# Cross-attention in two halves of tokens: a softmax in two groups with a running maximum, and the first key projections inside the last head pass

## The edit

- The last head pass does four of the eight key units (channels 0 to 511 of tokens 0 to 511), where the other passes project. The load of the key weights is issued ahead of the last pass's turns.
- The output products of the last pass go over four banks in place of two, and the layernorm of the first four sequences is done in pairs between them.
- The order behind it is: four query units for tokens 0 to 511, scores of sequences 0 to 3, four key units and four query units for tokens 512 to 1,023, scores of sequences 4 to 7.
- The softmax takes a maximum of sequences 0 to 3, shifts, exponentials and sums of these; then the maximum of 4 to 7, joined with the first, and the same for these. A factor `x_c` = exp(first maximum - joint maximum) corrects the first sum and the weights of the first group. The 128 x 2048 tiles are folded by halves (1024, 512, 256, 128) in place of one reduction over a strided view.
- TensorE no longer sums two of the exponentials. For five of the eight value units the bias is put into the bank by ScalarE in place of a matmul with one row of ones.

```diff
--- before.py
+++ after.py
...
-LN_GROUPS = [[(0, 4), (4, 4)], [(0, 2), (2, 2), (4, 2), (6, 2)], [(0, 2), (2, 2), (4, 2), (6, 2)]]
-PE_SUMS = 2
+LN_GROUPS = [[(0, 2), (2, 2), (4, 2), (6, 2)], [(0, 2), (2, 2), (4, 2), (6, 2)], [(0, 2), (2, 2), (4, 2), (6, 2)]]
+K2_TILES = (1, 2, 3, 4)
+UNITS = 24
...
-        x_sum = arena[:, 16384:16384 + 2048]
+        x_sum = w_area[:, 0:XH * P]
         k2_t = late[:, 3072:3072 + KC * T].rearrange("p (a b) -> p a b", b=T)
         att_t = late[:, XH * P:XH * P + 2 * D].rearrange("p (s n) -> p s n", s=2)
-        x_m = small[:, 128:256]
-        x_r = small[:, 256:384]
-        x_part = small[:, 384:512]
+        bias_v = late[:, 3072 + KC * T:3072 + KC * T + D]
+        x_m = [late[:, 7680:7808], late[:, 7808:7936]]
+        x_s = [late[:, 7936:8064], late[:, 8064:8192]]
+        x_r = [small[:, 128:256], small[:, 256:384]]
+        x_c = small[:, 384:512]
...
-            if p == LAST:
-                return (product_ps[3], pv_ps)[u % 2]
...
+        def turn_y_bank(b):
+
+            return banks[3 + b % 2] if b < BPH else banks[3]
+
         def turn2_bank(layer, b):
 
-            return banks[5 + b % 2] if layer == 0 else banks[5]
+            if layer == 1:
+                return banks[5]
+            return banks[5 + b % 2] if b < BPH else banks[3]
+
+        def proj2_bank(i):
+
+            if i < BPH:
+                return product_bank(f"G{KC * K2_TILES[i]}")
+            return banks[i % 3]
...
-            first_phase(NKV - 1)
-
             sp.wait_ge(w_ready, NT * NKV)
             sp.dma_start(wk2[:, :, :], t["wk2"]).then_inc(k2_in, 16)
+            first_phase(NKV - 1)
             sp.wait_ge(wo_ready, QPK * NKV)
             sp.dma_start(wq2[:, :, :], t["wq2"]).then_inc(q2_in, 16)
+            sp.wait_ge(group_done, GROUPS * 2 * NKV)
+            sp.dma_start(bias_v, t["bias_v"].partition_broadcast(P)).then_inc(params_in, 16)
             sp.wait_ge(out_done, OUTS * 2 * NKV)
             sp.dma_start(wv2[:, :, :], t["wv2"]).then_inc(v2_in, 16)
-            sp.wait_ge(proj2_done, 24)
+            sp.wait_ge(proj2_done, UNITS)
...
-            for first, count in LN_GROUPS[0]:
-                inverse_deviation(0, first, count)
+            add_part(LAST, 3)
+            inverse_deviation(0, 0, 2)
+            add_part(LAST, 7)
+            inverse_deviation(0, 2, 2)
+            add_part(LAST, 11)
+            add_part(LAST, 15)
+            inverse_deviation(0, 4, 2)
+            inverse_deviation(0, 6, 2)
...
+            def copy_k2(i):
+
+                n, half = i % KC, i // (2 * KC)
+                act.wait_ge(proj2_done, i + 1)
+                nc.scalar.activation(k2_t[:, n, half * HALF:(half + 1) * HALF], proj2_bank(i), ACT.Identity,
+                                     bias=bias_qk[:, 4 + n:5 + n]).then_inc(proj2_copied, 1)
...
+                    elif c in K2_TILES:
+                        copy_k2(K2_TILES.index(c))
...
+            def seed_bias(b):
+
+                i = 4 * KC + b
+                wait(act, proj2_copied, i - 2)
+                nc.scalar.activation(proj2_bank(i), bias_v, ACT.Copy).then_inc(bias_seeded, 1)
+
+            def copy_v2(b):
+
+                i = 4 * KC + b
+                act.wait_ge(proj2_done, i + 1)
+                nc.scalar.activation(v2[:, b, :], proj2_bank(i), ACT.Copy).then_inc(proj2_copied, 1)
+
+            copy_y(0)
+            copy_y(1)
+            scale_out(LAST, 3)
+            copy_y(2)
+            copy_y(3)
+            scale_out(LAST, 7)
+            scale_out(LAST, 11)
+            copy_x_t(0, 0, x2_t)
+            copy_x_t(0, 1, x2_t)
+            scale_out(LAST, 15)
+            copy_x_t(0, 2, x2_t)
+            copy_x_t(0, 3, x2_t)
+            wait(act, part_added, QPK * 2 * NKV)
+            for n in range(KC):
+                copy_y(BPH + n)
+                copy_q2(KC + n)
             for b in range(BPH):
                 copy_scores2(b)
-            for i in range(4):
-                copy_q2(i, 1)
-            for b in range(BPH, NB):
-                copy_scores2(b)
-            def copy_v2(b):
-                copy_proj2(16 + b, v2[:, b, :])
-
+            act.wait_ge(params_in, 64)
+            for b in range(BPH):
+                copy_x_t(0, BPH + b, x2_t)
+                copy_k2(2 * KC + b)
+                if b > 1:
+                    exps2(b - 2)
+            copy_q2(12)
+            exps2(2)
+            copy_q2(13)
+            exps2(3)
+            copy_q2(14)
+            copy_q2(15)
+            for b in range(BPH):
+                copy_scores2(BPH + b)
             copy_v2(0)
-            exps2(0)
+            seed_bias(3)
+            act.wait_ge(apart2_ready, 1)
+            nc.scalar.activation(x_c, x_c, ACT.Exp, scale=XSCALE).then_inc(factor2_ready, 1)
+            exps2(4)
             copy_v2(1)
-            exps2(1)
-            exps2(2)
-            copy_v2(2)
-            exps2(3)
-            exps2(4)
-            copy_v2(3)
+            seed_bias(4)
             exps2(5)
             exps2(6)
-            copy_v2(4)
+            copy_v2(2)
+            seed_bias(5)
             exps2(7)
-            for b in range(5, NB):
+            for b in range(3, NB):
                 copy_v2(b)
+                if b + 3 < NB:
+                    seed_bias(b + 3)
...
-            for first, count in LN_GROUPS[0]:
+            add_out(LAST, 0)
+            add_out(LAST, 1)
+            layernorm_stats(0, 0, 2, y_ready)
+            add_out(LAST, 2)
+            add_out(LAST, 4)
+            layernorm_apply(0, 0, 2)
+            layernorm_stats(0, 2, 2, y_ready)
+            add_out(LAST, 5)
+            add_out(LAST, 6)
+            layernorm_apply(0, 2, 2)
+            for u in (8, 9, 10, 12, 13, 14):
+                add_out(LAST, u)
+            for first, count in LN_GROUPS[0][2:]:
                 layernorm_stats(0, first, count, y_ready)
                 layernorm_apply(0, first, count)
 
-
-            for b in range(1, NB):
-                dve.wait_ge(scores2_copied, b + 1)
-                wait(dve, scores2_maxed, b - 1)
-                nc.vector.tensor_tensor(x_max, xs[:, SLOT[b], :], xs[:, SLOT[0], :] if b == 1 else x_max,
-                                        ALU.max).then_inc(scores2_maxed, 1)
-            dve.wait_ge(scores2_maxed, NB - 1)
-            nc.vector.tensor_reduce(x_m, x_max.rearrange("p (g q) -> p q g", q=P), AX.X, ALU.max).then_inc(max2_ready, 1)
-            dve.wait_ge(max2_ready, 1)
...
-            for b in range(NB):
-                shift(b)
-                if b >= PE_SUMS + 2:
-                    add_exps(b - 1)
-            dve.wait_ge(part_summed, 1)
-            nc.vector.tensor_reduce(x_part, banks[7].rearrange("p (g q) -> p q g", q=P), AX.X, ALU.add).then_inc(sum2_folded, 1)
-            add_exps(NB - 1)
-            dve.wait_ge(summed2, NB - 1 - PE_SUMS)
-            nc.vector.tensor_reduce(x_r, x_sum.rearrange("p (g q) -> p q g", q=P), AX.X, ALU.add).then_inc(sum2_folded, 1)
-            dve.wait_ge(sum2_folded, 2)
-            nc.vector.tensor_tensor(x_r, x_r, x_part, ALU.add).then_inc(sum2_folded, 1)
-            dve.wait_ge(sum2_folded, 3)
-            nc.vector.reciprocal(x_r, x_r).then_inc(sum2_folded, 1)
-            dve.wait_ge(sum2_folded, 4)
+            def fold(v, op, dst):
+
+                for n in (1024, 512, 256):
+                    step(nc.vector.tensor_tensor(v[:, 0:n], v[:, 0:n], v[:, n:2 * n], op))
+                step(nc.vector.tensor_tensor(dst, v[:, 0:P], v[:, P:2 * P], op))
+
+            def maximum2(h):
+
+                first = BPH * h
+                for b in range(first + 1, first + BPH):
+                    dve.wait_ge(scores2_copied, b + 1)
+                    step(nc.vector.tensor_tensor(x_max, xs[:, SLOT[b], :], xs[:, SLOT[first], :] if b == first + 1 else x_max,
+                                                 ALU.max))
+                fold(x_max, ALU.max, x_m[h])
+
+            def shift(h):
+                for b in range(BPH * h, BPH * (h + 1)):
+                    nc.vector.tensor_tensor(by_group(xs[:, SLOT[b], :]), by_group(xs[:, SLOT[b], :]), over_groups(x_m[h]),
+                                            ALU.subtract).then_inc(shifted2, 1)
+
+            def add_exps(h):
+
+                first = BPH * h
+                for b in range(first + 1, first + BPH):
+                    dve.wait_ge(exp2_done, b + 1)
+                    step(nc.vector.tensor_tensor(x_sum, xs[:, SLOT[b], :], xs[:, SLOT[first], :] if b == first + 1 else x_sum,
+                                                 ALU.add))
+                fold(x_sum, ALU.add, x_s[h])
+
+            maximum2(0)
+            shift(0)
+            add_exps(0)
+            maximum2(1)
+            step(nc.vector.tensor_tensor(x_m[1], x_m[1], x_m[0], ALU.max))
+            nc.vector.tensor_tensor(x_c, x_m[0], x_m[1], ALU.subtract).then_inc(apart2_ready, 1)
+            shift(1)
+            dve.wait_ge(factor2_ready, 1)
```

(255 more changed lines are left out.)

## What the kernel has to compute

```
x = layernorm(x + self_attention(x))          # dequantised 4-bit weights, rotary embedding, causal

Q, K, V = proj(x, Wq, bq), proj(ctx, Wk, bk), proj(ctx, Wv, bv)   # each (8*16, 128, 32)
scores = einsum('bqd,bkd->bqk', Q, K) / sqrt(32)                  # (128, 128, 128)
attn = softmax(scores, axis=0)                                    # over the 128 (sequence, head) pairs
x = layernorm(x + rearranged(einsum('bqk,bkd->bqd', attn, V)))

x = layernorm(x + feed_forward(x))            # main product, gates, top 2 of 8 experts, LoRA
```

## Baseline

| | |
|---|---|
| time, median of 3 runs | 711.3 us (708.06 to 711.74) |
| profiled execution | 712.35 us, its span 710.6 us |
| busy, share of the span | TensorE (PE) 92%, VectorE (DVE) 78%, ScalarE (ACT) 65%, GpSimd (POOL) 59% |
| granted TensorE clock, mean | 0.98 of full speed |

### Profiler output for the unedited kernel

How to read it: one execution, slowest core, us unless ns; L and a number is a source line. 1 busy time by engine, 2 the same in 40 slices (tenths; PEclk the granted TensorE clock), 3 DMA queues, 4 the chain that set the end, 5 groups by cost and what they waited for, 6 DMA issues and landing times. The chain is left out here.

```text
span 710.6 us, 10958 instructions
## 1 busy us (share of the span) xinstructions
PE 652.4 (92%) x3298; PEld 450.0 (63%) x3298; DVE 557.7 (78%) x866; ACT 460.2 (65%) x1260; POOL 419.3 (59%) x366
## 2 busy tenths in 40 slices
PE   6588989999999999999999999988999889958994
PEld 4366767867778778777787787754454443346551
DVE  5967978988999999999999999864440369998446
ACT  5377959879779788797897987975332546322000
POOL 1468699889989989988989989852120000012002
PEclk9789999999999999999999999999999999999997
DMA  6574831442441351252243222230010000020003
GB/s 212 167 208 110 251 82 44 125 114 49 116 125 45 92 156 46 71 159 54 46 147 99 52 72 78 50 129 0 5 55 1 1 1 1 0 93 1 1 1 118
DMA packets 29469, 56.46 MB, mean 79 GB/s; under 512 B 4705, under 2 KB 4961, under 8 KB 28898
## 3 DMA queue, kind: packets, MB, share of 16 engines
q1 hardware_dynamic: 29410, 55.76, 27.5%
HBM read 32.67 MB, written 2.10 MB: 49 GB/s over the span
## 5 line engine op out<-in xcount | busy, mean ns | idle before, releaser
L1034 DVE SCALAR_TENSOR_TENSOR arena<-ps,arena 128x512 f32<-128x512 f32 x288 | 212.9, 746 | 16.7 <-PE ps L1382 4.7
L1382 PE MATMUL ps<-x_hi,w_sb 128*128 128x512 f32 x384 | 174.9, 455 | 16.9 <-DVE arena L1034 8.2
L1062 DVE SCALAR_TENSOR_TENSOR y<-ps,arena,y 128x512 f32<-128x512 f32 x192 | 138.9, 745 | 23.6 <-PE ps L1441 19.4
L1382 PE MATMUL ps<-x_lo,w_sb 128*128 128x512 f32 x384 | 154.2, 401 | 0.0
L1441 PE MATMUL ps<-heads_hi,wo_sb 128*128 128x512 f32 x256 | 110.6, 432 | 3.8 <-DVE y L1062 2.4
L754 ACT ACTIVATE arena<-ps,small 128x128 f32<-128x128 f32 x256 | 90.6, 377 | 36.2 <-DVE small L1040 36.2
L587 POOL TENSOR_TENSOR arena<-arena,consts 128x512 f32<-128x512 f32 x75 | 96.7, 1289 | 22.6 <-DMA arena<-arena 21.2
L581 POOL TENSOR_TENSOR arena<-arena,consts 128x512 f32<-128x512 f32 x75 | 96.8, 1291 | 22.2 <-DVE arena L1034 22.1
L1382 PEld LDWEIGHTS ps<-x_hi,w_sb 128*128 128x128 f32 x384 | 74.1, 193 | 51.4 <-issue 11.4
L605 POOL TENSOR_TENSOR y<-arena,y 128x512 f32<-128x512 f32 x64 | 82.4, 1288 | 39.4 <-ACT arena L795 37.3
L708 POOL TENSOR_SCALAR var_eps<-mean_var 128x2 f32<-128x2 f32 (+1 forms) x10 | 6.5, 647 | 166.0 <-DVE mean_var L1181 166.0
(11 more groups left out here) (124 smaller groups left out, 961.0 us busy)
## 6 DMA issues: line engine op xcount, KB each, us to landing
arena<-arena SPq DMA_DIRECT2D x160, 128.0 KB, 2.3
arena<-in_qkv SPq DMA_DIRECT2D x48, 256.0 KB, 4.1
arena<-in_o SPq DMA_DIRECT2D x32, 256.0 KB, 3.8
arena<-in_x_t SPq DMA_DIRECT2D x8, 256.0 KB, 3.4
y<-in_x SPq DMA_DIRECT2D x4, 512.0 KB, 4.3
arena<-in_ctx_t SPq DMA_DIRECT2D x4, 512.0 KB, 6.6
out<-y SPq DMA_DIRECT2D x8, 256.0 KB, 2.2
arena<-in_wk SPq DMA_DIRECT2D x1, 1024.0 KB, 5.0
```

Of the source, the lines that this page charges most:

```text
L1034: nc.vector.scalar_tensor_tensor(acc, group_bank(p, KC * c + g), scale_of(p // 2, c, g), acc, ALU.mult, ALU.add).then_inc(dve_scaled, 1)
L1062: nc.vector.scalar_tensor_tensor(dst, by_tile(out_bank(p, u)), out_scale_of(p // 2, u), dst, ALU.mult, ALU.add).then_inc(out_added, 1)
L1382: mm = nc.tensor.matmul(group_bank(p, u), w_sb[:, c, g, :], part[:, g, half * HALF:(half + 1) * HALF], start=(k == 0), stop=(k == 1))
```

## Expected

The stretch from the last head pass to the first weighing was taken as bound by TensorE up to 570 us, then by VectorE; 711.3 - 4 (earlier second scores) - 14 (softmax) = 693 us, range 685 to 703.

## On the chip

Faster: a run takes 1.3% less time than it did.

The changed kernel takes 701.35 us (median of 4 runs, 701.25 to 701.42) against 711.52 us (4 runs, 708.06 to 711.90) of the kernel before: ratio 0.9867, 95% interval 0.984 to 0.9894, so 10.2 us or 1.3% faster. The spans of the two profiled executions are 699.6 and 710.6 us.

What follows compares the result with a forecast made beforehand.

Steps and rivals of the forecast that it cites:

- the main term: Softmax, first copy of the second score group to first weighing: about 35 us remain of 49.5 us, 14 us saved.
- the term for the stages ahead of it: Last head pass up to the second group of scores: that group starts some 4 us earlier, net.
- TensorE in the same stage: Value matmuls from the third score copy on: ten of eighty disappear, 30 us remain, about a tie with VectorE.
- Hidden work in the last head pass: Four moved key units, 13.8 us: about 6.4 us fit into TensorE's gaps, so the pass grows by about 7.4 us.
- Output products behind the pass: Behind the last pass: 13.8 us of units leave; layernorm interleaved with output products on four banks gives back about 2 us.
- The rival: ScalarE's fixed order makes projection copies wait for shifts; first group's ten operations return to the path: 716 us; slower, chance 0.04.
- The price put on it, 23 us: Softmax: first group's ten VectorE operations of 2.29 us back on the path, 693 + 23 = 716 us.

## Review

### Why the prediction was right, and which terms were off

The prediction was 693 us, with a range of 685 to 703, and 701.35 us were measured. The direction was right, and so was the main term; the term for the stages ahead of it had the wrong sign, and the time stayed inside the range, near its upper end, only because the range was wide enough for that.

**Main cause, the softmax in two groups: right.** The forecast was that the first four sequences' large VectorE operations run while TensorE does eight projection units, and that from the first copy of the second score group to the first weighing some 35 us remain of 49.5 us. The traces show 34.6 us: 14.9 us saved, 14 forecast. That the overlap carries the gain was shown by undoing it alone: with the first group's shifts, exponentials and sums held back until all scores were copied, the kernel took 727.5 us, a ratio of 1.024 (1.0183 to 1.0297) to the kernel before, where the changed kernel has 0.9867. That stage then took 62.1 us, of which 9.0 us are waits that this order of work adds; without them it would still be longer than the 49.5 us before. So without the overlap the two groups are a loss. On VectorE the 14.9 us are made up as follows: shifts and sums 13.3 us less (29.4 to 16.1), one maximum 2.5 us less, the folds by halves 1.8 us less, against 2.7 us more for the second copy and small operations.

**TensorE in the same stage: a tie, as forecast.** The forecast was that the value matmuls, ten fewer, take 30 us and just about tie with VectorE. They took 31.3 us, and the first product with weighed scores came 0.15 us behind them. In the kernel before, TensorE's work in this stage, 44.4 us without a wait, ended 1.8 us before that product. So by these rows the overlap on VectorE alone would not have given the whole gain: the two sums taken off TensorE (7.1 us) and the five bias matmuls (5.3 us) stood in front of the same product, and with them TensorE would have ended some 12 us later. That is an estimate from the spacing of these matmuls in the trace before; no run put them back, so how the gain is shared between the two engines' savings is not shown.

**Slips in the main term's working.** The listed operations of the 49.5 us (seven maxima, five sums, eight shifts, two reductions) come to 53 us: three of the seven maxima ran beside the projections already, so that seven large operations of the first group (four shifts, three sums) newly lie there, not ten. And the terms for what remains add up to 34.8 us, not to the 37.6 from which an overlap is then taken. The result, about 35 us, stands on the terms without that step.

**Hidden work in the last head pass: off in size.** The forecast was that 6.4 of the 13.8 us of the four key units fit into gaps of the pass, so that it grows by 7.4 us. The step that failed is that estimate of the gaps, read from TensorE's busy time and its overlaps. The waits of TensorE that the trace of the kernel before shows in the pass come to under 5 us, and they stand at given links of a chain (scores, maximum, exponentials, normalisation, turn, product with the values). A unit put ahead of such a link delays the links behind it: the third score product started 12.9 us into the pass in place of 8.0. Measured: the pass grew from 25.8 to 37.4 us, 11.7 us. The Trainium skill ("TensorE: Matmul & The Clock Gate", Part 2, Step-by-step: what each phase is for) says that matmuls stay in program order on TensorE, only weight loads being pulled ahead; the trace agrees: the eight matmuls of the unit that starts at 470.87 all come ahead of the second score product, which starts at 474.30, with no matmul of either among the other's.

**Output products behind the pass: wrong in sign.** The forecast was that the layernorm between the output products, on four banks, gives back about 2 us beyond the 13.8 us of units that left this part. Measured, the part behind the pass became 8.3 us shorter, not 13.8: 5.5 us were lost there. Before, the units had filled TensorE's waits for VectorE's additions (it was busy for 41.48 of 43.02 us); with them gone the waits are open, and the layernorm's operations, which VectorE does between two of these additions, stretch one of them to 3.10 us. Behind it six matmuls took 3.29 us, at a granted clock of 0.50, where six took 1.39 us at 1.00. With the units put back behind the pass, between the output products, the same four units cost 8.5 us there, against 10.5 us in the pass, and the way to the second scores was 2 us shorter (110.9 and 111.2 us against 113.0 and 113.3); timed side by side the kernel took 695.87 us against 698.57 us, with intervals of the ratios that overlap. So the move of the units into the pass contributes nothing to the gain; by the traces the kernel would be about 2 us shorter with them between the output products. The remaining 1.3 to 1.6 us by which this stretch is still longer than before were not taken apart, and neither the layernorm's new place nor the four banks was undone alone.

Together: +0.6 us ahead of the pass, +11.7 - 8.3 us in the two terms above, -14.9 us in the softmax, -0.1 us behind it: -11.0 us between the spans. The forecast had -4 and -14; its own terms for the first (7.4 - 13.8 - 2) add up to -8.4, and it does not say why it took -4. Measured is +3.4.

**The rival did not come.** The forecast named ScalarE's fixed order as the way to a slower kernel, if the copies of the projections had to wait for the shifts. The exponentials of the first group stand between those copies, at 1.9 us each within units of 3.44 us, and TensorE's eight units run from 544.83 to 573.63 us without a wait between them. The price put on it, 23 us, was near: with the first group's work held back, the stage grew by 27.6 us.

### What to carry to other kernels

A reduction over everything that has been produced (here a softmax over all sequences) can be split in groups with a running maximum, at the price of a correction of the first group; it pays only if another engine has enough work of its own to lay between the groups, and that work must be moved there (here 28.8 us of projections and turns beside 32 us of VectorE's). Where two engines end such a stage together, both have to get shorter: here TensorE's work in it went from 44.4 to 31.3 us as VectorE's stage went from 49.5 to 34.6. Before work is moved into a stage with gaps, add up the waits that the trace shows there, link by link, and ask what the work was filling where it stands now: here the same four units hid 3 us at the new place and 5 us near the old one.

### What was not expected of the hardware

- The granted clock of TensorE in the changed kernel was 0.50, its level of 1.2 GHz, from 509.8 to 515 us, after a stretch of 3.5 us (506.3 to 509.8) in which TensorE was busy for 0.44 us; six matmuls took 3.29 us there in place of 1.39 us. The Trainium skill ("TensorE: Matmul & The Clock Gate", Part 1, What's actually happening) has the two levels and says that a lack of activity brings the lower one; the trace agrees. Dense matmuls of this kind start 0.43 us apart there, in place of 0.23, which is 1.2 of the 1.9 us, and the eight matmuls of the turn behind took 1.49 us in place of 0.88: by these, the clock after the wait cost nearly 2 us beyond the wait itself, an estimate.
- One reduction of 128 x 2048 to 128 x 128 over a strided view took 3.66 us in the kernel before; four `tensor_tensor` instructions that fold by halves took 1.24, 0.70, 0.44 and 0.29 us in the changed kernel, 2.7 us, though together they read nearly twice as many elements (3,840 in place of 2,048 in each partition) and wait for one another.
- The start of the last pass lay between 457.2 and 463.7 us in the six traces, in which the work ahead of it is the same but for two loads. Stages were therefore compared from that point on, and not by spans alone.
